# An eight-core graph, expert and slice-attention kernel: a rebuilt front, a stacked bf16 bias, decay rows by DMA, a new order of stages, and no dummy products in the second half

## The chip, the cores and the metric

One Trainium2 chip, all 8 cores, one program on each with its own sixteen graphs. The metric is device time in microseconds (us) of the slowest core. The kernel before took 310.75 us (median of 3 runs, 310.1 to 313.64).

## The reference, cut to what matters

`x` is 128 graphs of 64 nodes with 128 features. Four blocks follow one another, each added to x after a layer norm:

```python
x = x + gnn0(layernorm(x), adj)     # e = a1.Wh_i + a2.Wh_j, masked softmax over j, times Wh, elu
x = x + ffn0(layernorm(x))          # shared expert + 8 routed experts (top 2), 128 -> 512 -> 128, exact gelu, biases
x = x + gnn1(layernorm(x), adj)     # leaky relu scores, softmax over i, times h, gelu
x = x + ffn1(layernorm(x))          # slice attention: 64 slices x 8 heads, a two-way state-space scan over the slices
```

In `ffn0` the routed bias is `sum_e mask[s, e] * b2p[e]` plus the shared `b2s`. In `ffn1` each head's nodes are softly assigned to 64 slices, the slice tokens go through `zxbcdt = u @ in_w.T`, a causal convolution of 3 taps, `h = h * exp(dt * -exp(A_log)) + dt * B x` forwards and backwards, a gate with silu(z), an rms norm and `out_w`, and are spread back to the nodes.

## The kernel before, in words

A core has 16 graphs, 1024 rows, in 8 tiles of 128 rows (two graphs a tile), and two groups of 4 tiles. Matmuls that need precision split each operand in a bf16 high and low part and take three products.

The program is two blocks of five instruction streams (TensorE, ScalarE, VectorE, GpSimd, SyncE). Each stream is a list of named stages, and the order of each list is written out in a table, `FIRST_ORDER` and `LAST_ORDER`. A name with `'` is group 1, `A3-1` is the second half of group 0, `H-5` is expert 5. Streams are in order: a stage that waits holds all that stand behind it on its engine. All DMAs are issued by SyncE.

*First block.* A0 to A2: statistics and normalised `xh`. A3: transposes to `hT`. A4, A5: scores, mask, row maxima. E6, A6, A7, A8: exponentials, `wh`, transposed probabilities, products. A9 to A11: `z`, its elu and the sum to X. B11 to A15: second norm, h2T, `h2hi` and `h2lo`, the router's logits. A16, A17, R: routing, which ends in `mask`. Then the experts, nine with the shared one, for two groups: H (12 products of 512 columns), ScalarE's H (gelu twice for each of 4 banks, L700 and L701), L (VectorE, `g_lo`, L798), Y (48 products of 128 columns), T (added to X with `mask4`). W casts an expert's weights to `w_hi` on VectorE (L954) and subtracts to `w_lo` on GpSimd (L479); the two `w_stage` buffers are filled by SyncE when `w_lo` of the expert before the last is there. H-e waits for `w_lo` of e. A18, A19, M2: the mask transposed, times `b2`, added to X. P0 to P6 prepare the second block's weights; K0, K1 constants. Hot and Warm are dummy products on zeros. The C stages are the second graph layer of group 0, woven into group 1's experts (and group 1's into the second block).

*Second block.* Fa (logits and values of a tile, 6 products), Fe (softmax over slices), Fb (slice sums), Fc, Ft (transposes; Ft also moves `swp` to `swT` by 4 DMAs), DT, D1, D2, D3 (the time steps), X, Xs (convolution), DA (decay to R6), Z (the gate), Sx, Sm, Sa (scans, L1657 and L1659, `comb`, `K` L1669), Sb, Sy, Sc, Sd, Se, Sg (back to the nodes, out). In Sa two products of `sel6` (6 x 128) with `R6` (L1300) spread the decay rows over 128 partitions in PSUM, where the scans read them. Keep (L1234) is a dummy product of 512 columns on bank 5, whose result nobody reads.

## Time and profile before

| what | us |
|---|---|
| median of 3 timed runs | 310.75 |
| the profiled execution, whole time | 311.57 |
| its span on the slowest core (core 1) | 309.9 |
| spans of the eight cores | 304.8 to 309.9 |
| TensorE busy, of the span | 287.4 (93%) |
| VectorE busy | 243.2 (78%) |
| ScalarE busy | 200.5 (65%) |
| GpSimd busy | 107.5 (35%) |

The mean granted TensorE clock of core 1 is 0.982 of 2.4 GHz. An engine's busy time says how much of the span it worked, not what it waited for; that is read stretch by stretch. PE is TensorE, PEld its weight loads, DVE VectorE, ACT ScalarE, POOL GpSimd, SP SyncE.

### The profile page before, as it was taken

What the parts mean: (1) busy time and instruction counts of PE and PEld (TensorE: products, weight loads), DVE (VectorE), ACT (ScalarE), POOL (GpSimd) and SP (SyncE); (2) the same over time, 40 slices, a digit from 0 to 9 for tenths busy, and PEclk for the clock granted to TensorE, in tenths of its full rate; (3) what the DMA queues carried; (4) which work ended last, traced back from release to release, by engine and by line L of the source; (5) the groups of instructions that cost most, each with busy time, mean ns of one, the idle gap of its engine ahead of it and who ended that gap; (6) DMA issues with size and microseconds to landing.
All of it is one profiled execution on the core that took longest, in us unless ns stands there. A gap on an engine that the chain in (4) does not pass through costs nothing. (4 is left out here: it accounts for less than half of the span.)

```text
span 309.9 us, 7478 instructions; the slowest of 8 cores (304.8 to 309.9 us)
## 1 busy us (share of the span) xinstructions
PE 287.4 (93%) x2883; PEld 188.1 (61%) x2883; DVE 243.2 (78%) x606; ACT 200.5 (65%) x362; POOL 107.5 (35%) x124
## 2 busy tenths in 40 slices
PE   8889698799799999999699899999999999999996
PEld 3554466577377757886467556485655466766554
DVE  5586987998879868689988889975999985598520
ACT  1425996999879999999548357993245945223331
POOL 6152845065202100143433113247362135326220
PEclk9978999999799999999999999999999999999999
...
GB/s 103 153 217 144 68 206 171 124 72 102 2 0 2 2 1 3 2 2 34 0 2 37 36 0 36 53 56 22 3 0 19 0 9 2 0 3 3 1 56 82
DMA packets 17512, 14.16 MB, mean 46 GB/s; under 512 B 12410, under 2 KB 14339, under 8 KB 17476
## 3 DMA queue, kind: packets, MB, share of 16 engines
...
q8 instruction: 23, 0.38, 0.5%
...
## 5 line engine op out<-in xcount | busy, mean ns | idle before, releaser
L700 ACT ACTIVATE g_hi<-banks,b 128x512 bf16<-128x512 f32 x72 | 51.2, 711 | 4.9 <-PE banks L580 4.7
L798 DVE TENSOR_TENSOR g_lo<-banks,g_hi 128x512 bf16<-128x512 f32 x72 | 46.2, 683 | 10.1 <-ACT banks L701 9.6
L701 ACT ACTIVATE banks<-banks,b 128x512 f32<-128x512 f32 x72 | 49.6, 689 | 0.0
L591 PE MATMUL banks<-w_hi,g_hi 128*128 128x128 bf16 x288 | 49.2, 219 | 0.4 <-DVE X L807 0.3
L592 PE MATMUL banks<-w_lo,g_hi 128*128 128x128 bf16 x288 | 49.2, 219 | 0.0
L593 PE MATMUL banks<-w_hi,g_lo 128*128 128x128 bf16 x288 | 49.1, 219 | 0.0
L578 PE MATMUL banks<-h2hi,w_hi 128*128 128x512 bf16 x72 | 27.9, 387 | 3.9 <-DVE g_lo L798 3.7
L479 POOL TENSOR_TENSOR w_lo<-w_stage,w_hi 128x1024 bf16<-128x1024 f32 x9 | 19.2, 2130 | 30.9 <-DVE w_hi L954 29.6
L591 PEld LDWEIGHTS banks<-w_hi,g_hi 128*128 128x128 bf16 x288 | 28.2, 98 | 2.6 <-issue 1.0
L592 PEld LDWEIGHTS banks<-w_lo,g_hi 128*128 128x128 bf16 x288 | 28.2, 98 | 1.5 <-issue 0.3
L593 PEld LDWEIGHTS banks<-w_hi,g_lo 128*128 128x128 bf16 x288 | 28.2, 98 | 0.0
L580 PE MATMUL banks<-h2hi,w_lo 128*128 128x512 bf16 x72 | 28.0, 390 | 0.0
L579 PE MATMUL banks<-h2lo,w_hi 128*128 128x512 bf16 x72 | 27.9, 388 | 0.0
L546 POOL TENSOR_TENSOR inw_lo<-inw_stage,inw_hi 128x1168 bf16<-128x1168 f32 x4 | 9.6, 2402 | 43.4 <-ACT inw_hi L773 43.4
L1497 POOL TENSOR_TENSOR delta<-diag,dtm 128x512 f32<-128x512 f32 x16 | 19.1, 1214 | 10.8 <-DVE B L1659 10.8
L1505 POOL TENSOR_TENSOR sw<-em_d,rden_d 128x512 f32<-128x512 f32 x8 | 8.3, 1042 | 36.2 <-DVE rden_d L1558 32.2
L814 DVE SCALAR_TENSOR_TENSOR X<-banks,mask,X 128x128 f32<-128x128 f32 x64 | 17.9, 341 | 0.4
L1514 POOL TENSOR_TENSOR xd<-xtok,fd 128x512 f32<-128x512 f32 x8 | 10.0, 1249 | 20.0 <-DVE attT_c L1678 20.0
L1134 PE MATMUL banks<-UT_hi,inw_hi 128*128 128x512 bf16 x40 | 15.2, 379 | 0.4 <-DVE cv L1634 0.4
L1136 PE MATMUL banks<-UT_hi,inw_lo 128*128 128x512 bf16 x40 | 15.2, 379 | 0.0
L1135 PE MATMUL banks<-UT_lo,inw_hi 128*128 128x512 bf16 x40 | 15.2, 379 | 0.0
L578 PEld LDWEIGHTS banks<-h2hi,w_hi 128*128 128x128 bf16 x72 | 7.1, 99 | 13.0 <-issue 4.2
...
## 6 DMA issues: line engine op xcount, KB each, us to landing
w_stage<-in_experts SPq DMA_DIRECT2D x9, 512.0 KB, 6.2
...
wo_stage<-in_hy_outT SPq DMA_DIRECT2D x4, 256.0 KB, 4.3
...
adj_a<-in_adj SPq DMA_DIRECT2D x1, 256.0 KB, 3.3
W_x<-in_W_x SPq DMA_DIRECT2D x1, 256.0 KB
```

Of the source, the lines that this page charges most:

```text
L479: pool.tensor_tensor(m.w_lo[:, e, :], m.w_stage[e % 2][:], m.w_hi[:, e, :], ALU.subtract).then_inc(k_.w_lo, 1)
L578: pe.matmul(psH[k][:], m.w_hi[:, e, f], m.h2hi[:, at], start=True, stop=False)
L579: pe.matmul(psH[k][:], m.w_hi[:, e, f], m.h2lo[:, at], start=False, stop=False)
L580: pe.matmul(psH[k][:], m.w_lo[:, e, f], m.h2hi[:, at], start=False, stop=True).then_inc(c.hidden_ps, 1)
L591: pe.matmul(out, m.g_hi[e % 3][:, k, tok(t)], m.w_hi[:, e, d], start=(k == 0), stop=False)
L592: pe.matmul(out, m.g_hi[e % 3][:, k, tok(t)], m.w_lo[:, e, d], start=False, stop=False)
L593: last = pe.matmul(out, m.g_lo[e % 3][:, k, tok(t)], m.w_hi[:, e, d], start=False, stop=(k == FFC - 1))
L700: act.activation(m.g_hi[e % 3][:, k, :], psH[k][:], ACT.Gelu, bias=bias)
L701: act.activation(psH[k][:], psH[k][:], ACT.Gelu, bias=bias).then_inc(c.gelu, 1)
L798: dve.tensor_tensor(m.g_lo[e % 3][:, k, :], psH[k][:], m.g_hi[e % 3][:, k, :], ALU.subtract).then_inc(p.lo, 1)
L814: last = dve.scalar_tensor_tensor(x1, psY[(E9 * g + e) % 2][:, tok(t)].rearrange("p (t o) -> p t o", t=1), m.mask4[:, t, e - 1:e], x1, ALU ...
L1497: last = pool.tensor_tensor(by_head(m.delta[t % 2][d][:]), diag, spread(m.dtm[g % 2][:, t, d * HEADS:(d + 1) * HEADS]), ALU.mult)
```

## The change

1. *Front.* The dummy products of the first block are fewer and elsewhere (Hot 28 to 23, Warm 13 to 10); K1 is split, so that A4 waits for the first layer's vectors alone; adj of layer 0 is loaded by halves; X of group 1 is loaded eighth; ScalarE casts `w_hi` of experts 0 and 1 (a new stage W). The elu is taken apart: exp of `z` itself, `max(z, 0) + X` at once (B9), then `min(exp, 1) - 1` added. The second norm has its own statistics. W on GpSimd waits for `xh` of group 1 ahead of experts 1 and 2.
2. *Scores.* They are kept negated (`far - score`), so that one `min` reduction gives the bias of the exponential.
3. *Routed bias.* The mask and `b2` are stacked in three bf16 parts at partitions 0, 32 and 64 (hi, lo, hi against hi, hi, lo), and A18 and A19 are bf16 transposes and products.
4. *W_x.* P0 takes 4 products of 128 columns with all 128 rows for 8 of 64 columns with 64 rows.
5. *Decay rows.* D3 is one multiplication, DA one f32 transpose; `dAT` goes to a DRAM tensor and comes back as `dA_rows`, two DMAs of 64 partitions for a tile (Db), double-buffered. Sa leaves TensorE, and the scans read `dA_rows`.
6. *Order.* Both tables are new, without Keep in the second.

```diff
-    "tensor": """Hot-12 Hot-1 Hot-1 Hot-7 K1 A3-0 A3-1 A4-0 A4-1 A6-0 A6-1 A7-0 A7-1 A8-0 A8-1 Hot-5 Warm-0 P0-0 A14-0
+    "tensor": """Hot-8 K1-0 Hot-3 A3-0 A3-1 Hot-1 A4-0 A4-1 Hot-2 A6-0 A6-1 A7-0 Hot-1 A8-0 A7-1 A8-1 Hot-3 Warm-0 P0-0
...
-    return dve.scalar_tensor_tensor(buf.em[:, at, :], buf.keep[:, at, :], neg,
-                                    bank[:, columns(h, NODES)].rearrange("p (t c) -> p t c", c=NODES),
-                                    ALU.subtract, ALU.add)
+    return dve.tensor_tensor(buf.em[:, at, :], buf.far[:, at, :],
+                             bank[:, columns(h, NODES)].rearrange("p (t c) -> p t c", c=NODES), ALU.subtract)
...
-    return dve.tensor_scalar(buf.negmax[:, at], buf.rowmax[:, at], -1.0, None, ALU.mult)
+    return dve.tensor_reduce(buf.negmax[:, at], buf.em[:, at, :], AX_X, ALU.min)
...
             def W(_g, e):
-                pool.wait_ge(k_.w_hi, e + 1)
-                if e == 1:
-                    pool.wait_ge(s.normed2, 2)
-                elif e == 2:
+                if e < 2:
+                    pool.wait_ge(k_.w_first, e + 1)
+                else:
+                    pool.wait_ge(k_.w_hi, e - 1)
+                if e in (1, 2):
                     pool.wait_ge(s.normed, 2 * GROUPS)
...
                 for t in range(TPG):
-                    last = pe.transpose(bC[0:EXPERTS, tok(t)], m.mask[:, t, :], m.ident[:])
+                    last = pe.transpose(maskT_bank[:, tok(t)], m.mask3[:, t, :], m.ident_bf[:])
...
-                    last = pe.matmul(bC[:, tok(t)], m.maskT[:, tok(t)], m.b2[:], start=True, stop=True)
+                    last = pe.matmul(bC[:, tok(t)], m.maskT[:, tok(t)], m.b2_parts[:], start=True, stop=True)
...
+            def W(_g, e):
+                act.wait_ge(w_in[e % 2], 16)
+                act.copy(m.w_hi[:, e, :], m.w_stage[e % 2][:]).then_inc(k_.w_first, 1)
...
+                dve.tensor_copy(part(0), m.mask[:]).then_inc(b.parts, 1)
+                dve.tensor_copy(part(2), m.mask[:]).then_inc(b.parts, 1)
+                dve.wait_ge(b.parts, 3 * g + 1)
+                dve.tensor_tensor(part(1), m.mask[:], part(0), ALU.subtract).then_inc(b.parts, 1)
...
-                dve.wait_ge(s.z, upto(g, h))
-                dve.tensor_scalar(A.ez[:, at, :], A.z[:, at, :], 0.0, None, ALU.min).then_inc(s.zneg, halves(h))
...
+            def B9(g, h=None):
+                at, x = tiles_in(h), of_half(g, h)
+                dve.wait_ge(s.z, upto(g, h))
+                dve.scalar_tensor_tensor(X[:, x, :], A.z[:, at, :], 0.0, X[:, x, :], ALU.max, ALU.add).then_inc(s.relu, halves(h))
...
-                dve.scalar_tensor_tensor(A.z[:, at, :], A.z[:, at, :], 0.0, A.ez[:, at, :], ALU.max,
-                                         ALU.add).then_inc(s.elu, halves(h))
+                dve.tensor_scalar(A.ez[:, at, :], A.ez[:, at, :], 1.0, -1.0, ALU.min, ALU.add).then_inc(s.elu, halves(h))
...
-            def Sa(g, t):
-                T = TPG * g + t
-                pe.wait_ge(q.R6_in, 96 * g + 96)
-
-                if T == 0:
-                    pe.wait_ge(s.swp, TILES)
-                after(pe, s.scf, T)
-                after(pe, s.scb, T)
-                for d in range(2):
-                    last = pe.matmul(b_dA[d][:], m.sel6[:], m.R6[:, d * HEADS:(d + 1) * HEADS, t, :],
-                                     start=True, stop=True)
-                last.then_inc(s.dA_ps, 1)
...
-                dve.wait_ge(s.dA_ps, T + 1)
+                dve.wait_ge(dA_in[t % 2], 32 * (T // 2) + 32)
...
-                dve.tensor_tensor_scan(m.F[:, 1:DI + 1], b_dA[0][:], m.delta[t % 2][0][:], 0.0, ALU.mult,
+                dve.tensor_tensor_scan(m.F[:, 1:DI + 1], m.dA_rows[t % 2][:, 0, :], m.delta[t % 2][0][:], 0.0, ALU.mult,
...
+                rows = m.dA_dram[g].rearrange("b t d s -> (t d) b s")
+                sp.dma_start(rows, m.dAT[:].rearrange("p (b s) -> p b s", b=2)).then_inc(q.dA_out, 16)
+
+            def Db(g, t):
+                T = TPG * g + t
+                sp.wait_ge(q.dA_out, 16 * g + 16)
+
+                after(sp, s.scf, T - 1)
+                after(sp, s.scb, T - 1)
+                for b in range(2):
+                    row = m.dA_dram[g, b, t].rearrange("(o d) s -> o (d s)", o=1).to_broadcast([NODES, DTS * SLICES])
+                    sp.dma_start(m.dA_rows[t % 2][half_rows(b)].rearrange("p d s -> p (d s)"), row).then_inc(dA_in[t % 2], 16)
```

Three places of the program, by what each engine now issues in which order.

VectorE, from the second norm of group 0 to the routing, before (h2hi and h2lo are what the first expert waits for):

```order
L180 TENSOR_SCALAR veps_a<-mv_a 128x2
L190 TENSOR_SCALAR xh_a<-X,mv_a,rstd_a 128x128 x4
L168 BN_STATS stats_a<-X 128x6 x4
L898 CAST h2hi<-hT_a 128x256
L900 TENSOR_TENSOR h2lo<-hT_a,h2hi 128x256
L898 CAST h2hi<-hT_a 128x256
L900 TENSOR_TENSOR h2lo<-hT_a,h2hi 128x256
```

and now:

```order
L180 TENSOR_SCALAR veps<-mv 128x2
L993 TENSOR_SCALAR wa<-ones,banks 128x64 x2
L190 TENSOR_SCALAR xh_a<-X,mv,rstd 128x128 x4
L919 CAST h2hi<-hT_a 128x256
L921 TENSOR_TENSOR h2lo<-hT_a,h2hi 128x256
L919 CAST h2hi<-hT_a 128x256
L921 TENSOR_TENSOR h2lo<-hT_a,h2hi 128x256
```

The statistics of group 1, which wait for the second half of X, no longer stand between `xh` and `h2hi`; two columns of `wa` do, ahead of `xh`.

TensorE, at the start of the second block, before (L1134 to L1136 are Fa, L252 is C3', L1234 is Keep):

```order
L1136 MATMUL banks<-wfx_hi,h3lo 128x512
L1234 MATMUL banks<-h3hi 128x512 x4
L1134 MATMUL banks<-weff_hi,h3hi 128x512
L1135 MATMUL banks<-weff_lo,h3hi 128x512
L1136 MATMUL banks<-weff_hi,h3lo 128x512
L1134 MATMUL banks<-wfx_hi,h3hi 128x512
L1135 MATMUL banks<-wfx_lo,h3hi 128x512
L1136 MATMUL banks<-wfx_hi,h3lo 128x512
L252 MATMUL banks<-ident,xh_c 128x128 x4
L1234 MATMUL banks<-h3hi 128x512 x7
```

and now, from the end of the third Fa:

```order
L1158 MATMUL banks<-wfx_hi,h3lo 128x512
L1193 MATMUL banks<-fx,sw 64x65 x16
L247 MATMUL banks<-ident,xh_c 128x128 x4
L1193 MATMUL banks<-fx,sw 64x65 x16
L206 MATMUL banks<-hT_c,wa 64x256 x2
L210 MATMUL banks<-wa,hT_c 64x64 x8
```

Three Fa follow one another with nothing between, and C3' has moved behind Fb-0.

SyncE, in the second block, before (R6 is written six times for each group):

```order
L1708 DMA CS<-xs4 64x512
L1729 DMA swT10<-swp0 64x4x64 x4
L1729 DMA swT11<-swp1 64x4x64 x4
L1718 DMA R6<-dAT 1x64x64 x6
L1708 DMA CS<-xs4 64x512
L1718 DMA R6<-dAT 1x64x64 x6
L1729 DMA swT12<-swp0 64x4x64 x4
```

and now:

```order
L1715 DMA dA_dram<-dAT 64x2x64
L1725 DMA dA_rows0<-dA_dram 64x1024 x2
L1736 DMA swT10<-swp0 64x4x64 x4
L1725 DMA dA_rows1<-dA_dram 64x1024 x4
L1725 DMA dA_rows0<-dA_dram 64x1024 x2
L1709 DMA CS<-xs4 64x512
L1715 DMA dA_dram<-dAT 64x2x64
L1725 DMA dA_rows0<-dA_dram 64x1024 x2
L1742 DMA out_x<-X 128x128
L1736 DMA swT11<-swp1 64x4x64 x4
```

The four DMAs to `dA_rows1` are tiles 1 and 3; those of tile 2 stand behind them.

## Rows read from the trace of the kernel before

**Rows 1.** Windows, core 1; columns as in their first line, busy us and instructions.

```profile
core 1: us, PE busy (x) PEld busy (x) DVE busy (x) ACT busy (x) POOL busy (x), PEclk, DMA share, GB/s
28.20:149.30 121.10, 111.25 (x1212) 79.96 (x1212) 103.40 (x263) 111.24 (x197) 40.79 (x30) 0.99 0.18 51
151.10:177.00 25.90, 23.69 (x253) 15.56 (x253) 22.87 (x66) 15.35 (x32) 8.24 (x14) 1.00 0.13 22
177.00:307.60 130.60, 128.46 (x1288) 78.53 (x1288) 97.30 (x201) 64.64 (x109) 47.62 (x52) 1.00 0.10 20
```

**Rows 2.** Timeline of the front: start, us, engine, line, what [idle before <-releaser].

```profile
1.25 6.74 PE L665 MATMUL banks<-zeros 128*128 128x512 bf16 x21 [1.25 <-DVE zeros L957]
...
5.60 1.28 DVE L190 TENSOR_SCALAR xh_a<-X,mv_a,rstd_a 128x128 f32<-128x128 f32 x4 [0.80 <-POOL rstd_a L185]
...
8.19 0.63 PE L617 MATMUL banks<-ident,xh_a 128*128 128x128 f32 x4
...
10.90 0.40 ACT L731 ACTIVATE p_a<-em_a,negmax_a 128x128 f32<-128x128 f32 x1 [1.62 <-DVE negmax_a L222]
...
13.36 0.69 DVE L954 CAST w_hi<-w_stage 128x1024 bf16<-128x1024 f32 x1 [1.76 <-DMA w_stage<-in_experts]
...
14.13 2.13 POOL L479 TENSOR_TENSOR w_lo<-w_stage,w_hi 128x1024 bf16<-128x1024 f32 x1 [7.88 <-DVE w_hi L954]
...
14.40 0.42 DVE L863 TENSOR_TENSOR z_a<-banks,rden_a 128x256 f32<-128x256 f32 x1
...
14.86 1.54 DVE L866 TENSOR_SCALAR ez_a<-z_a 128x256 f32<-128x256 f32 x1
...
16.77 1.52 DVE L866 TENSOR_SCALAR ez_a<-z_a 128x256 f32<-128x256 f32 x1
...
21.82 1.28 DVE L190 TENSOR_SCALAR xh_a<-X,mv_a,rstd_a 128x128 f32<-128x128 f32 x4 [0.46 <-POOL rstd_a L185]
...
23.75 0.80 ACT L751 COPY hT_a<-banks 128x256 f32<-128x256 f32 x2 [0.96 <-PE banks L649]
...
25.98 0.87 DVE L168 BATCH_NORM_STATS2 stats_a<-X 128x6 f32<-128x128 f32 x4 [2.88 <-DMA X<-in_x]
...
28.22 0.39 PE L578 MATMUL banks<-h2hi,w_hi 128*128 128x512 bf16 x1
...
34.66 0.38 PE L578 MATMUL banks<-h2hi,w_hi 128*128 128x512 bf16 x1
```

**Rows 3.** Groups of instructions: casts and bias, 28.2 to 149.4 us; bf16 transposes, whole span.

```profile
L773 ACT CAST inw_hi<-inw_stage 128x1168 bf16<-128x1168 f32 x2 | 2.4, 1190 | 0.0
L602 PE MATMUL banks<-ident,mask 128*8 128x128 f32 x8 | 1.2, 272 | 0.0
L608 PE MATMUL banks<-b,maskT 9*128 9x128 f32 x16 | 2.3, 283 | 0.0
L1241 PE MATMUL banks<-ident_bf,dparts 128*48 128x128 bf16 x8 | 0.8, 223 | 0.0
```

**Rows 4.** DMA issues: count, KB each, median us to landing.

```profile
w_stage<-in_experts SPq DMA_DIRECT2D x9, 512.0 KB, 6.2
...
X<-in_x SPq DMA_DIRECT2D x1, 256.0 KB, 12.0
```

**Rows 5.** Waits of TensorE, 28.2 to 149.3 us: total, times, longest.

```profile
PE banks L578 <- DVE g_lo L798: 3.7, 3, 2.1
PE banks L617 <- DVE xh_a L190: 3.0, 1, 3.0
```

**Rows 6.** Window of the slow clock, core 1, columns as in rows 1.

```profile
80.00:84.00 4.00, 4.00 (x15) 1.63 (x14) 3.51 (x8) 3.56 (x7) 0.00 (x0) 0.57 0.01 4
```

**Rows 7.** Groups of TensorE: the dummies of the second block, the decay products.

```profile
L1234 PE MATMUL banks<-h3hi 128*128 128x512 bf16 x24 | 6.3, 379 | 0.0
...
L1300 PE MATMUL banks<-R,sel 6*128 6x512 bf16 x16 | 4.8, 379 | 0.0
```

**Rows 8.** Durations min/median/max in ns of K and of delta.

```profile
L1669 DVE TENSOR_TENSOR K<-comb,Gm x8: 691/692/1415, 218.8 to 289.7; 128x512 f32<-128x512 f32 x8
...
L1497 POOL TENSOR_TENSOR delta<-diag,dtm x16: 1037/1042/1526, 207.2 to 280.4; 128x512 f32<-128x512 f32 x16
```

More of the change, by code:

```diff
@@ L338, in C4 @@
         dve.wait_ge(m.loads.adj1, 16)
-        dve.tensor_scalar(C.keep[:], C.adj[:, tiles_of(g), :], 0.0, NEG1, ALU.is_gt, ALU.mult).then_inc(v.mask, 1)
+        dve.tensor_scalar(C.far[:], C.adj[:, tiles_of(g), :], 0.0, NEG1, ALU.is_le, ALU.mult).then_inc(v.mask, 1)
     def C5(g):
@@ L393, in first_layers @@
     p = m.space.sems("bp", "lo")
-    k_ = m.space.sems("k", "zeros zeroed identity ones preset wa scaled rank step w0 w1 w_hi w_lo")
+    k_ = m.space.sems("k", "zeros zeroed identity ones preset wa scaled rank step w0 w1 w_first w_hi w_lo")
     psH, psY, bA, bC = m.bank[0:4], m.bank[4:6], m.bank[6], m.bank[7]
     w_in = [k_.w0, k_.w1]
+    maskT_bank = bC[0:96, 0:GW // 2].bitcast(BF16)
     def a_bank(h):
@@ L435, in P0 @@
             def P0(_g, _k):
+                sp.wait_ge(k_.preset, 1)
                 for dst, src in m.small:
```

304 lines of the change are left out of this document (155 added, 149 removed).

## The prediction

> **What bounds the kernel now.** I read the busy time by stretch first, because an average over the whole program would mix stages with different limits [rows 1]. TensorE is the first suspect in each. From the first expert product (28.2 us) to the last (149.3) it is busy 111.25 of 121.1 us, but ScalarE is busy 111.24 there as well, so this stage has two engines at their limit. From 177 us to the last product TensorE is busy 128.5 of 130.6 us and VectorE only 97.3: here TensorE alone sets the time, and a product that goes is worth its own length. Between 151.1 and 177 us TensorE is busy 23.69 of 25.9 us, but part of that is dummies, and VectorE (22.87) is what moves the work on. What stands ahead of 28.2 us is a chain of waits, and it is read in the timeline [rows 2]: the first transposes at 8.19 us start when 21 dummies end, though their input was written from 5.60 us on; two tensor_scalars of VectorE (L866) take 1.54 and 1.52 us; and at 25.98 us VectorE comes out of a wait for the second half of X, while the copy of h2T, on which the first expert waits, was done at 24.55.
>
> **The front.** Four terms, each a piece of one chain that ends with the first expert product at 28.22 us.
>
> (a) 21 dummies and four small products stood ahead of A3; now 11 dummies and one. The 21 took 6.74 us, 0.32 each [rows 2], so ten fewer end 3.2 us earlier, at about 4.8. Then xh binds: VectorE began it at 5.60 and wrote its first half in half of 1.28 us, so 6.2 us. Gain 8.19 - 6.2 = 2.0 us. GpSimd's added presets stand ahead of its first power, where two of its mask steps were taken out, so I count no change there.
>
> (b) ScalarE now casts w_hi of expert 0 between its copies of hT and the exponentials. A cast of this kind took 1.19 us for 1168 columns [rows 3], and it waits for a load of 512 KB that was the thirteenth in the queue, and whose cast on VectorE could begin only at 13.36 us [rows 2]. It is now the seventh, half of adj and six small loads gone from ahead of it. I take 0.5 us lost; the bounds are 0 (it lands while ScalarE is idle anyway) and 3.6 (it lands as late as before: cast to 14.5, and the exponentials, which began at 10.90, 3.6 us late).
>
> (c) From the first z at 14.40 us to xh at 21.82 was 7.42 us, with the two slow L866 in it. They go; in their place stand max-and-add on X, one tensor_scalar and one add for each half, plus the statistics' last steps of group 1 and two wa. Eight instructions of z's width at its 0.42 us make 3.4, four statistics at the 0.87 us of four, and thirteen small ones at an estimated 0.13: VectorE's row is 5.9 us long. Gain 1.5 us; bounds -0.8 (the new tensor_scalars run as slowly as L866, 1.1 us more each) and 3.1 (the two L866 whole).
>
> (d) X of group 1 was the 28th load, landing 12.0 us after its issue [rows 4]; it is now the eighth, and its statistics stand ahead of z, where VectorE waits for TensorE anyway. So h2hi and h2lo need not queue behind it: 26.85 - 24.55 = 2.3 us; bounds 1 and 2.9 (the wait noted in front of it).
>
> Sum: 2.0 - 0.5 + 1.5 + 2.3 = 5.3 us, range 1 to 8. From there to the second expert I count no gain: 28.22 to 34.66 was 6.4 us [rows 2], and although xh of group 1 now comes before the routing's steps, w_lo of expert 1 waits for it on GpSimd, and VectorE's next short steps meet that subtraction (2.13 us, as the first one [rows 2]).
>
> **The expert stage.** The routed bias was four f32 transposes (1.2 us for both groups) and f32 products (2.3 us); it becomes four blocks of four bf16 products, and a block of four such took 0.4 us [rows 3]: 3.5 - 1.6 = 1.9 us less on TensorE. VectorE gets three small copies per group and one less reduction step: even. Against it, two casts of inw that ScalarE did while idle in the front now lie in the stage: 2.4 us [rows 3] on an engine 92% busy; I count half, 1.2. TensorE idles 9.9 us in the stage [rows 1], 3.7 for g_lo and 3.0 for xh [rows 5], and after one such wait its mean granted clock is 0.57 from 80 to 84 us, that is 1.2 GHz for most of it, which costs 1.7 us [rows 6]. The order is new throughout and the weights are asked for sooner, so I let 2.5 of these 11.6 us return; bounds -3 (a worse order) and 8. Net gain 1.9 + 2.5 - 1.2 = 3.2 us.
>
> **The start of the second half.** 24 dummies go. They are 6.3 us busy [rows 7], all in slots where TensorE would wait for VectorE or ScalarE, so I count 0. What they cover is the clock: the granted clock was 1.00 (2.4 GHz) here, and without them TensorE works 23.69 - 6.3 = 17.4 of 25.9 us. If the clock fell to 1.2 GHz for the stretch, 34.8 us of work would stand in it, 8.9 too many; below, half of that is the rival.
>
> **The dense stretch.** Each tile had a pair of products (L1300) that spread the decay rows: 0.60 us a pair by the busy time [rows 7], of which some 0.07 overlaps the next product; 8 x 0.53 = 4.3 us. Four bf16 transposes per group become one f32: 0.2 us together. In their place a tile gets two DMAs of 256 KB. The trace has no broadcast; the nearest row is w_stage, 512 KB in 6.2 us [rows 4]. SyncE issues the rows of tile 3 only after the scans of tile 1, and those of tile 2 behind them. From the end of tile 1's scans to tile 2's, VectorE has comb, K, Sy-0, Fb-3', Sm-2, Fc-3', Sm-3, Sc-0 and Sy-1, about 8.8 us by the stage lengths seen before, and TensorE has DT', Sd-0, Sc-1, X-0' and X-1' between the two Sb, 10.8 us; a pair at 6.2 + 6.2 would be 1.6 us late for TensorE. The 6.2 is a median among other loads; I count 0, bounds 0 to 3. Gain 4.5 us.
>
> The scans also read the rows from SBUF and no longer from PSUM. What that can do stands in the trace: K (L1669, both inputs in SBUF) mostly took 0.69 us and at worst 1.42, and a delta of GpSimd 1.04 and at worst 1.53 [rows 8], each where the two lay side by side. If each of 16 scans waits for one GpSimd operation of about 1 us, VectorE gets 16 us more in a stretch where it has 33 idle; I count 0, and up to 3 us for the late ones. The Trainium skill (SBUF — State Buffer, Who interferes with whom) says that a VectorE instruction with two SBUF inputs and a GpSimd instruction that reads SBUF exclude each other, the later one waiting for the whole of the earlier; by that rule both engines lengthen at every scan that meets a delta or an xd. The trace agrees for K (1.42 us); no row shows it for a scan.
>
> **Sum.** 5.3 + 3.2 + 0 + 4.5 = 13.0 us off the profiled execution's 311.57 (span 309.9, the rest around it): 298.6. The median of the three timed runs is 310.75, 0.8 lower, which gives 297.8; I say 298.
>
> **Rivals.**
> *ScalarE holds the expert stage.* For: 111.24 us busy of 121.1, with two casts added. Against: it idled nearly 10 us there. Then only the front's 5.3 less 2.4 arrives at the stage's end, plus 4.5 later: 311.6 - 7.4 = 304.2.
> *The clock falls after 151 us.* For: the fall after 80 us came behind an idle time of 2.1 us [rows 5, 6], and between the halves there is one of 1.8 (149.3 to 151.1). Against: there the clock held in spite of it, ahead of the first dummy. Half of 8.9 us lost: 303.0.
> *The broadcasts set the pace of the second half: slower than before.* Place: the scans of the six tiles whose rows may be fetched only when an earlier tile's scans are done. Up to 8.8 us per tile it is hidden, beyond that each us is paid six times; 13.0 us are used up at 11.0 us per tile. A queued load of 256 KB did take 12.0 us [rows 4]: 6 x 3.2 = 19.2 us, so 317.8. Against: the queue was full then, and later it is nearly empty (share 0.10 [rows 1]).
> *The front's gain isn't there* (b at its 3.6, c at -0.8): 298.6 + 3.1 + 2.3 = 304.0; it stays faster.
>
> **How the numbers follow.** Forecast 0.60, ScalarE 0.15, the clock 0.10, the front 0.08, broadcasts 0.05, the rest 0.02. About 1% (3.1 us) is what a measurement of this kernel can tell from no change, so faster means under 307.6. The first holds nearly all of the forecast and most of the next three (two of them together would be near 308): 0.88. Same 0.06, slower 0.06. Range: below, the front at 8, and 6 of the expert stage's idle time, 298.6 - 2.7 - 6 = 290; above, one rival and part of another, 307.
>
> **What would show it.** Right: A3 near 6 us, the first expert product at 22 to 24 us with no wait for X ahead of h2hi, no L866 of 1.5 us; the last expert product at 139 to 142 us; the clock at 1.00 where the dummies were; from there to the end 4 to 5 us less than the 158.8 us before. Wrong: ScalarE idle on its load ahead of the exponentials; a row of 1.2 GHz after the start of the second half; VectorE's scans waiting for dA_rows, with TensorE idle ahead of Sb; more idle time in the expert stage than 9.9 us.

## The result and the profile after

The changed kernel took 301.25 us (median of 4 runs, 300.55 to 304.98), against 310.84 for the kernel before on the same chip (310.1 to 313.64): a ratio of 0.971, 95% interval 0.966 to 0.976. That is 3.3 us above the 298 of the prediction. The profiled execution took 301.52 us, 299.8 of it span, and core 1 is the slowest core again. Where a stage's length is given "with the clock held", it is read on a core whose granted clock is 1.00 over that stretch. While e_sel and e_hot ran, the granted clock was lowered for long stretches (e_sel on both dies, e_hot on one), so these two have no ratio with an interval.

The windows of core 1 after the change, in the stretches of [rows 1] (columns as there; the third one is the pause between the halves):

```profile
0.00:25.60 25.60, 19.52 (x115) 10.40 (x116) 15.74 (x77) 9.14 (x26) 11.09 (x32) 0.93 0.65 166
25.60:140.00 114.40, 106.69 (x1205) 77.72 (x1203) 97.26 (x262) 112.72 (x199) 38.74 (x25) 1.00 0.18 59
140.00:142.90 2.90, 0.00 (x0) 0.00 (x0) 1.13 (x4) 0.00 (x0) 1.15 (x1) 1.00 0.00 0
142.90:169.50 26.60, 19.25 (x228) 13.13 (x228) 22.74 (x65) 15.24 (x32) 10.02 (x16) 1.00 0.13 30
169.50:297.50 128.00, 123.27 (x1266) 77.32 (x1266) 97.58 (x190) 64.46 (x109) 49.18 (x50) 1.00 0.20 51
```

Set beside [rows 1] this gives the account of the whole change:

| stretch, core 1 | before | after | gained | forecast |
|---|---|---|---|---|
| up to the first expert product | 28.2 | 25.6 | 2.6 | 5.3 |
| expert stage | 121.1 | 114.4 | 6.7 | 3.2 |
| pause between the halves | 1.8 | 2.9 | -1.1 | none |
| start of the second half | 25.9 | 26.6 | -0.7 | 0 |
| dense stretch | 130.6 | 128.0 | 2.6 | 4.5 |

The five add up to 10.1 us, which is the difference of the two profiled executions (311.57 - 301.52), where the forecast had 13.0. The total came within 3 us of it, but the terms did not: two are about half of what was said, one is double, one of 0 came at -0.7, and one was not there.

The timeline of the front, core 1 (start, us, engine, line, what [idle before <-releaser]):

```profile
6.15 0.38 PE L614 MATMUL banks<-ident,xh_a 128*128 128x128 f32 x2
...
9.64 1.04 ACT L763 CAST w_hi<-w_stage 128x1024 bf16<-128x1024 f32 x1 [2.04 <-DMA w_stage<-in_experts]
...
10.59 0.40 ACT L729 ACTIVATE p_a<-em_a,negmax_a 128x128 f32<-128x128 f32 x1
...
14.10 0.42 DVE L882 TENSOR_TENSOR z_a<-banks,rden_a 128x256 f32<-128x256 f32 x1 [0.62 <-PE banks L639]
...
20.47 0.69 POOL L185 TENSOR_TENSOR rstd<-veps,minus_half 128x2 f32<-128x2 f32 x1 [0.96 <-DVE veps L180]
...
21.76 0.42 DVE L993 TENSOR_SCALAR wa<-ones,banks 128x64 f32<-128x64 f32 x2 [1.37 <-PE banks L674]
22.10 1.11 DVE L190 TENSOR_SCALAR xh_a<-X,mv,rstd 128x128 f32<-128x128 f32 x4
```

Beside [rows 2]: the first transposes moved from 8.19 to 6.15 us as forecast, but the first exponential only from 10.90 to 10.59, because ScalarE stood for 2.04 us on the load of the expert's weights. z moved from 14.40 to 14.10, and xh of the second norm came even later, 22.10 for 21.82: `rstd` was there at 21.16, but VectorE first had to write two columns of `wa`, and waited 1.37 us for their product. Only behind xh does the change gain: 3.5 us to the first expert product where there were 6.4. On core 7, with the same z (14.10) and the clock held, xh is 1.7 us earlier, because the product that `wa` waits for stands behind P0 and dummies, which there ran at full clock:

```profile
20.09 0.43 DVE L993 TENSOR_SCALAR wa<-ones,banks 128x64 f32<-128x64 f32 x2 [0.20 <-PE banks L674]
20.43 1.11 DVE L190 TENSOR_SCALAR xh_a<-X,mv,rstd 128x128 f32<-128x128 f32 x4
```

The granted clock on core 1 and core 2 (window rows; PEclk is the third number from the end):

```profile
core 1: us, PE busy (x) PEld busy (x) DVE busy (x) ACT busy (x) POOL busy (x), PEclk, DMA share, GB/s
12.00:14.90 2.90, 1.47 (x10) 0.85 (x9) 1.70 (x8) 1.83 (x10) 1.95 (x2) 1.00 0.91 156
14.90:18.30 3.40, 3.40 (x10) 1.80 (x11) 2.53 (x13) 1.70 (x3) 1.01 (x1) 0.50 0.92 298
```

```profile
core 2: us, PE busy (x) PEld busy (x) DVE busy (x) ACT busy (x) POOL busy (x), PEclk, DMA share, GB/s
...
141.90:148.70 6.80, 5.27 (x13) 1.42 (x12) 5.92 (x18) 2.73 (x6) 2.09 (x3) 0.50 0.00 0
```

TensorE worked half of the 2.9 us ahead of 14.9 us on core 1, and then was at 1.2 GHz (cores 2 and 4 worked only 1.4 of the 3.0 us from 12 us on, and their clock held, so such idle pieces do not always end in a fall); on core 2 it stood still for the pause between the halves, and then was at 1.2 GHz. Core 5, whose clock never fell, had its first expert product at 23.85 us, 1.8 us ahead of core 1, though its first transposes came 0.7 us later (6.86). The time is that of the slowest core, so a fall on any one of eight cores counts.

The kernel before did not hold the clock in the front either. Its rows on core 1 and on core 5:

```profile
20.00:22.00 2.00, 2.00 (x11) 2.00 (x11) 1.47 (x11) 0.38 (x1) 0.91 (x2) 0.50 0.80 197
```

```profile
21.00:24.00 3.00, 3.00 (x16) 2.88 (x15) 2.03 (x11) 1.16 (x1) 1.38 (x2) 0.50 0.86 201
```

All eight of its cores were at 1.2 GHz from 19 to 22 us on, two of them for 6.8 us (core 1 is one), five for 10.2 and core 5 for 13.7. After the change three cores were, for 3.4 us each.

The pause between the halves, GpSimd's timeline on core 1, and the waits of TensorE in the dense stretch (total, times, longest):

```profile
137.70 1.16 POOL L545 TENSOR_TENSOR wo_lo<-wo_stage,wo_hi 128x512 bf16<-128x512 f32 x1 [5.35 <-ACT wo_hi L784]
141.44 1.15 POOL L545 TENSOR_TENSOR wo_lo<-wo_stage,wo_hi 128x512 bf16<-128x512 f32 x1 [2.58 <-DVE X L816]
```

```profile
PE banks L1208 <- DVE U L1576: 1.0, 1, 1.0
PE banks L1382 <- DVE X L1696: 0.9, 1, 0.9
PE banks L1326 <- DVE K L1670: 0.8, 1, 0.8
```

The wait of 2.58 us between two subtractions is the stage Z0, which clears the first half's semaphores, 51 of them now and 38 before (the clears run from 137.75 to 141.30 us, the first of them beside the first subtraction); the last subtraction then ends last and holds the block's end. In the dense stretch TensorE idles 4.7 us where it idled 2.1, most of it on VectorE. What VectorE met there, a scan that begins while GpSimd is at xd (timeline, core 1):

```profile
218.27 1.20 POOL L1520 TENSOR_TENSOR xd<-xtok,fd 128x512 f32<-128x512 f32 x1
```

```profile
218.48 2.07 DVE L1658 TENSOR_TENSOR_SCAN F<-dA_rows,delta 128x512 f32<-128x512 f32 x1
220.47 1.19 DVE L1660 TENSOR_TENSOR_SCAN B<-dA_rows,delta 128x512 f32<-128x512 f32 x1
```

The first scan ends 1.1 us after xd has ended (219.47), as if it had waited for it; its usual length is 1.2 us. Five of the 16 scans took 1.56 to 2.07 us, 3.3 us more than at 1.20 each. And the DMAs (count, KB, median us to landing):

```profile
dA_rows<-dA_dram SPq DMA_DIRECT2D x16, 256.0 KB, 4.4
```

### The profile page after: what moved, and what is told of

Its sections match the earlier page's. It is cut to its first block and busy times, and to the rows that moved or that the text cites. A ratio compares the mean times of both kernels' runs of the same rounds, so it can differ in the third digit from the quotient of the medians.

```text
span 299.8 us, 7356 instructions; the slowest of 8 cores (296.6 to 299.8 us)
## 1 busy us (share of the span) xinstructions
PE 268.7 (90%) x2813; PEld 178.6 (60%) x2813; DVE 234.7 (78%) x597; ACT 201.6 (67%) x364; POOL 110.2 (37%) x124
## 5 line engine op out<-in xcount | busy, mean ns | idle before, releaser
L800 DVE TENSOR_TENSOR g_lo<-banks,g_hi 128x512 bf16<-128x512 f32 x72 | 46.7, 684 | 10.2 <-ACT banks L699 9.9
L698 ACT ACTIVATE g_hi<-banks,b 128x512 bf16<-128x512 f32 x72 | 53.8, 747 | 0.3
L699 ACT ACTIVATE banks<-banks,b 128x512 f32<-128x512 f32 x72 | 52.2, 725 | 0.0
L572 PE MATMUL banks<-h2hi,w_hi 128*128 128x512 bf16 x72 | 27.3, 380 | 4.1 <-DVE g_lo L800 4.1
L585 PEld LDWEIGHTS banks<-w_hi,g_hi 128*128 128x128 bf16 x288 | 28.2, 98 | 3.9 <-issue 1.7
L586 PEld LDWEIGHTS banks<-w_lo,g_hi 128*128 128x128 bf16 x288 | 28.2, 98 | 1.3
L587 PEld LDWEIGHTS banks<-w_hi,g_lo 128*128 128x128 bf16 x288 | 28.2, 98 | 0.0
L573 PE MATMUL banks<-h2lo,w_hi 128*128 128x512 bf16 x72 | 27.3, 379 | 0.0
L574 PE MATMUL banks<-h2hi,w_lo 128*128 128x512 bf16 x72 | 27.3, 379 | 0.0
L1503 POOL TENSOR_TENSOR delta<-diag,dtm 128x512 f32<-128x512 f32 x16 | 18.1, 1157 | 12.9 <-DVE B L1660 9.5
L1520 POOL TENSOR_TENSOR xd<-xtok,fd 128x512 f32<-128x512 f32 x8 | 11.3, 1409 | 21.6 <-DVE attT_c L1679 14.4
L545 POOL TENSOR_TENSOR wo_lo<-wo_stage,wo_hi 128x512 bf16<-128x512 f32 x4 | 4.8, 1198 | 28.4 <-ACT wo_hi L784 25.8
## 6 DMA issues: line engine op xcount, KB each, us to landing
X<-in_x SPq DMA_DIRECT2D x2, 128.0 KB, 2.4
adj_a<-in_adj SPq DMA_DIRECT2D x2, 128.0 KB, 4.3
```

The lines of the kernel that those rows point to most:

```text
L572: pe.matmul(psH[k][:], m.w_hi[:, e, f], m.h2hi[:, at], start=True, stop=False)
L573: pe.matmul(psH[k][:], m.w_hi[:, e, f], m.h2lo[:, at], start=False, stop=False)
L574: pe.matmul(psH[k][:], m.w_lo[:, e, f], m.h2hi[:, at], start=False, stop=True).then_inc(c.hidden_ps, 1)
L585: pe.matmul(out, m.g_hi[e % 3][:, k, tok(t)], m.w_hi[:, e, d], start=(k == 0), stop=False)
L586: pe.matmul(out, m.g_hi[e % 3][:, k, tok(t)], m.w_lo[:, e, d], start=False, stop=False)
L587: last = pe.matmul(out, m.g_lo[e % 3][:, k, tok(t)], m.w_hi[:, e, d], start=False, stop=(k == FFC - 1))
```

## The experiments

Twelve kernels ran. Nine are the changed kernel with one edit, e_hot and e_best are the changed kernel with several, and e_before_nokeep is the kernel before with one; tables of stage names are the two order tables.

**The cast of expert 0 behind the copies of wh (e_w0).**

```diff
-    "scalar": """K0 A3-0 A3-1 W-0 E6-0 A6-0 E6-1 A6-1 A7-0
+    "scalar": """K0 A3-0 A3-1 E6-0 A6-0 E6-1 A6-1 W-0 A7-0
```

> The changed kernel with one stage moved: ScalarE casts w_hi of expert 0 behind its second copy of wh, not ahead of the exponentials. Theory (the cast costs more than the 0.5 us that the forecast gave it): in the changed kernel ScalarE sat idle 2.04 us for this load and the first exponential began at 10.59 us, though its input was there at 8.67. Then the first exponential starts near 8.7, the first z (14.10) near 12.5, and with everything else as it was the first expert product stands about 1.5 us earlier, at 24.1. Rival (the front's end is set by the wait for K1-1 behind the dummies, and not by the exponentials): z is earlier, but xh of the second norm still starts near 22.1 and the first expert product stays at 25.6 within 0.5; time unchanged, ratio to the kernel before 0.971.

Measured: ratio 0.976 (0.971 to 0.982). The timeline of core 1, where the clock held:

```profile
8.56 0.40 ACT L729 ACTIVATE p_a<-em_a,negmax_a 128x128 f32<-128x128 f32 x1 [1.10 <-DVE negmax_a L217]
...
10.64 1.05 ACT L763 CAST w_hi<-w_stage 128x1024 bf16<-128x1024 f32 x1
11.59 0.55 ACT L737 ACTIVATE attT_a<-banks 64x128 f32<-64x128 f32 x2
11.84 2.12 POOL L471 TENSOR_TENSOR w_lo<-w_stage,w_hi 128x1024 bf16<-128x1024 f32 x1 [4.42 <-ACT w_hi L763]
12.19 0.71 PE L639 MATMUL banks<-wh_a,attT_a 128*128 128x128 f32 x4 [1.71 <-ACT attT_a L737]
```

The exponential starts 2.0 us earlier, as the theory said, and z at 13.01 instead of 14.10. But the cast now stands ahead of attT, for which TensorE waits 1.71 us, and w_lo now lies beside VectorE's steps on z. From the first transposes (5.92) to the first expert product (23.20) it is 17.3 us, on core 5 of the changed kernel 17.0; on the four cores whose clock held it is 17.2 to 18.4. So the cast's 2 us are real, and moving it here only moved them. The clock fell in the front on four cores, and the time was theirs.

**K1 of the second layer behind the transposes (e_k1).**

```diff
-        Warm-1 K1-1 Warm-2 A14-0 A14-1 Hot-1
+        Warm-1 Warm-2 A14-0 A14-1 K1-1 Hot-1
...
-        A12-1 K1-1 A13-0 A13-1 A15-0 A15-1 A16
+        A12-1 A13-0 A13-1 A15-0 A15-1 K1-1 A16
```

> The changed kernel with K1 of layer 1 moved: TensorE issues its two small products behind the second norm's transposes, and VectorE writes the two wa behind h2lo, not ahead of xh. Theory (term c of the forecast failed because xh of the second norm waits for wa, and wa for a product that stands behind P0 and dummies): xh starts at 20.4 instead of 22.10, its second half at 21.2, the first expert product at 24.6 instead of 25.61, and the whole program is 1.0 us shorter (ratio 0.968). Rival (TensorE is held until 22.3 anyway by its own queue, P0 and Warm): the transposes start at 22.3 to 22.7 as before, 0 to 0.4 us gained.

Measured: ratio 0.978 (0.972 to 0.985). On core 7, clock held, it is 16.5 us from the first transposes (7.02) to the first expert product, in the changed kernel 16.9 on the same core: 0.4 us gained, the most that the rival allows, though not by its mechanism, since the transposes do start earlier. xh begins at 19.56 (20.43 in the changed kernel) and h2lo is done at 22.78 (23.39), and then the dummies stand ahead of the first expert product:

```profile
22.62 1.04 PE L663 MATMUL banks<-zeros 128*128 128x512 bf16 x4
...
23.50 0.38 PE L572 MATMUL banks<-h2hi,w_hi 128*128 128x512 bf16 x1
```

Here too the slowest core is one whose clock fell (core 2 from 14 to 25 us, first expert product at 27.94), so the gain never reached the time.

**Z0 ahead of P5-3, and between P5-3 and P6-2 (e_z0, e_z0b).** The first line with + is e_z0, the second e_z0b.

```diff
-        W-8 P5-0 P5-1 P0-1 P0-2 C1 P6-1 P5-2 P4-0 C10 P5-3 P6-2 Z0 P6-3
+        W-8 P5-0 P5-1 P0-1 P0-2 C1 P6-1 P5-2 P4-0 C10 Z0 P5-3 P6-2 P6-3
+        W-8 P5-0 P5-1 P0-1 P0-2 C1 P6-1 P5-2 P4-0 C10 P5-3 Z0 P6-2 P6-3
```

> The changed kernel with one stage of GpSimd moved: Z0, which clears the semaphores of the first block, stands ahead of P5-3, so nothing but two subtractions is left at the block's end. Theory (the break between the halves grew from 1.84 to 2.97 us because Z0 stands between P6-2 and P6-3, 2.58 us of it, and P6-3 then ends last): GpSimd's last subtraction moves ahead of the last addition to X, the break is 1.8 to 2.0 us, and 1.0 us is gained (ratio 0.968). Rival (the block's end is set by VectorE's last additions at 141.1 and the barrier behind them, whatever GpSimd does): break unchanged at 2.9 to 3.0, no gain.

> The changed kernel with Z0 of GpSimd between P5-3 and P6-2 (ahead of P5-3 it made the break 1.5 us long instead of 3.0, but held P5-3, whose stage buffer ScalarE then waited for, and the expert stage became 1.4 us longer). Theory: here GpSimd has nothing to do from 130.5 to 135.9 us, so the 51 clears are hidden; the expert stage stays at 114.3 us on a core whose clock holds, the break is 1.5 us, the whole program 1.5 us shorter, and because TensorE stands still for less time no core falls to 1.2 GHz at 141 to 150 us (in the changed kernel and the first variants 13 of 32 cores did, with the break of 1.5 us none of 8). Rival: the clears wait for the last experts wherever they stand, and the break stays at 3.0.

Measured: e_z0 0.973 (0.968 to 0.979), e_z0b 0.967 (0.962 to 0.973). The windows, e_z0 on core 4 (expert stage and pause) and then e_z0b on core 7 (all four stretches):

```profile
24.32:139.89 115.57, 106.75 (x1205) 77.77 (x1203) 98.66 (x262) 112.44 (x199) 39.92 (x26) 1.00 0.20 58
139.89:141.38 1.49, 0.00 (x0) 0.03 (x1) 1.13 (x5) 0.04 (x1) 0.04 (x2) 1.00 0.00 0
```

```profile
23.10:137.37 114.27, 106.67 (x1205) 77.74 (x1203) 97.24 (x262) 112.55 (x199) 39.25 (x26) 1.00 0.19 59
137.37:138.86 1.49, 0.00 (x0) 0.03 (x1) 1.13 (x4) 0.04 (x1) 0.68 (x3) 1.00 0.00 0
138.86:166.76 27.90, 20.56 (x235) 13.63 (x236) 23.85 (x66) 15.57 (x32) 9.98 (x16) 1.00 0.13 30
166.76:292.25 125.49, 121.70 (x1261) 76.75 (x1259) 97.23 (x189) 64.01 (x108) 49.19 (x50) 1.00 0.21 52
```

(The third stretch runs to the first product of X here, 1.3 us further than in the table above.) The pause falls from 2.97 to 1.49 us in both. In e_z0 the expert stage pays 1.4 us for it, since P5-3 is late; in e_z0b it pays nothing. So Z0's place is the pause's growth, shown. The second part of the theory holds as well: over all the variants of the changed kernel, with a pause of 2.5 to 3.0 us the clock fell between 140 and 151 us on 34 of 64 cores (27 of 56 without e_sel, whose clock was lowered there already), with 1.5 us on none of 32. In the kernel before, with and without its dummies, the pause was 1.5 to 1.9 us, and it fell on none of 16. The ratio of e_z0b lies below that of the changed kernel, but their intervals overlap; the stage rows, not the ratio, carry this reading.

**24 dummies put back, and taken out of the kernel before (e_keep, e_before_nokeep).**

```diff
-    "tensor": """Fa-0 Fa-1 Fa-2 Fb-0 C3' Fb-1 C4' Fc-0 Ft-0 C6' Fa-3 Ft-1 Fc-1 Fb-2 C8' Ft-2
-        Fb-3 Fc-2 Ft-3 C12' Fc-3
+    "tensor": """Fa-0 Keep-4 Fa-1 Fa-2 Keep-2 Fb-0 C3' Keep-2 Fb-1 C4' Keep-2 Fc-0 Ft-0 C6' Fa-3 Keep-2 Ft-1 Fc-1 Fb-2 C8' Keep-3 Ft-2
+        Fb-3 Keep-2 Fc-2 Ft-3 Keep-4 C12' Keep-3 Fc-3
```

> The changed kernel with 24 dummy products of 512 columns put back on TensorE between the products of the second half's start, in the slots where it waits. Theory of the forecast (they cost and give nothing there): the stretch from the first product of the second half to the third tile group's Fa stays at 26.6 us, within 0.5, and the ratio at 0.971; the granted clock is 1.00 with or without them. Rival A (they kept the clock up on the cores that the profile of core 1 does not show: core 2 of the changed kernel fell to 1.2 GHz from 141.9 to 148.7): no core falls there, and the spans of the cores draw together by up to 1 us. Rival B (they stand in the way of real products): up to 6.3 us slower in that stretch, ratio up to 0.99.

> The kernel before with nothing changed but the 24 dummy products of the second block taken out. Theory of the forecast (they lie in idle slots and cost nothing; the clock holds without them): the stretch from the first product of the second half to the first X stays at 27.2 us within 0.3, the ratio at 1.00. Rival A (some of them delay real products: put into the changed kernel they made this stretch 1.5 us longer): 0.5 to 1.5 us shorter. Rival B (the clock falls without them): a core at 1.2 GHz between 150 and 177 us, 1.7 us or more longer, ratio up to 1.01.

Measured: e_keep 0.980 (0.974 to 0.985), e_before_nokeep 1.001 (0.997 to 1.005). The start of the second half, first e_keep on core 4 (27.91 us in the changed kernel on core 5), then the kernel before and the kernel before without dummies, both on core 0:

```profile
141.26:170.66 29.40, 25.12 (x259) 16.02 (x260) 24.16 (x67) 15.56 (x32) 9.98 (x16) 1.00 0.12 28
```

```profile
149.24:176.42 27.18, 25.00 (x258) 16.03 (x259) 23.94 (x67) 15.66 (x32) 8.21 (x14) 1.00 0.13 21
```

```profile
148.90:176.00 27.10, 20.71 (x234) 13.60 (x235) 23.74 (x67) 15.68 (x32) 8.20 (x14) 1.00 0.12 21
```

In the old order the dummies cost 0.1 us (27.2 on most cores with them, 26.9 to 27.4 without), so the forecast's 0 stands, and rivals A and B of e_before_nokeep fall. In the new order, where I placed them, they cost 1.5 us, which is a matter of my placing. They did not keep the clock: in e_keep it fell on four cores, 0.7 to 1.3 us behind the pause and ahead of the first dummy. They may have shortened the falls, 3.4 us on each of the four; without dummies 22 of 30 such falls lasted 6.8 us. A fall cost 1.1 us at most in this stretch (29.0 us instead of 27.9, e_k1 on core 2).

**Four casts from ScalarE to VectorE (e_act), and the products of the bias five times (e_bias5).** In e_act the stage P5 leaves ScalarE's table and stands in VectorE's behind L-4, L-6, L-0' and L-1'.

```diff
-                act.copy(m.inw_hi[:, k, :], m.inw_stage[k % 2][:]).then_inc(w.inw_hi, 1)
+                dve.tensor_copy(m.inw_hi[:, k, :], m.inw_stage[k % 2][:]).then_inc(w.inw_hi, 1)
```

```diff
-                for t in range(TPG):
-                    last = pe.matmul(bC[:, tok(t)], m.maskT[:, tok(t)], m.b2_parts[:], start=True, stop=True)
+                for _ in range(5):
+                    for t in range(TPG):
+                        last = pe.matmul(bC[:, tok(t)], m.maskT[:, tok(t)], m.b2_parts[:], start=True, stop=True)
```

> The changed kernel with the four casts of inw (1.2 us each, 4.8 us) moved from ScalarE to VectorE. Theory (ScalarE is the engine that sets the expert stage now: it is idle only 1.7 us of 114.3, TensorE 7.6): the stage gets shorter by 2 to 4 us, from 114.3 to about 111.5, TensorE's idle time falls below 5, and the ratio goes to 0.962. Rival (TensorE's chain with VectorE's g_lo sets it, and ScalarE is only full because its instructions follow each other): the stage stays at 114.3 within 0.5, or grows by up to 3 us because VectorE's casts lie ahead of g_lo and the additions to X.

> The changed kernel with each of A19's products of the bias issued five times instead of once: 32 products of 0.06 us more, 1.8 us of work that changes nothing, which is what the f32 form of the bias cost more. Theory of the forecast (a product less on TensorE is worth its length in the expert stage): the stage is 1.8 us longer, 116.1 on a core whose clock holds. Rival (ScalarE sets the stage, so TensorE's work fits in its idle time): 0 to 0.6 us longer, and TensorE's idle time falls from 7.6 to about 6.

Measured: e_act 0.988 (0.982 to 0.995), e_bias5 0.977 (0.972 to 0.983). The expert stage with the clock held, e_act on core 6, and e_bias5 on core 3:

```profile
23.70:141.46 117.76, 105.82 (x1190) 77.69 (x1203) 102.77 (x266) 108.92 (x195) 38.73 (x25) 1.00 0.20 57
```

```profile
24.09:139.24 115.15, 108.23 (x1237) 79.49 (x1235) 96.92 (x262) 112.87 (x199) 38.75 (x25) 1.00 0.19 59
```

ScalarE was relieved of 4.8 us, and the stage grew by 3.5, from 114.3 to 117.8 (to 119.4 on the four cores where the clock fell between 80 and 89 us, behind the same stall): the 2 to 4 us that the theory expected from a lighter ScalarE did not come, though its busy time is 112.7 of 114.4 us. One stall makes up the growth, 3.75 us of TensorE at 76 us, and the cause is in the timelines of GpSimd and VectorE on core 6:

```profile
73.58 2.40 POOL L540 TENSOR_TENSOR inw_lo<-inw_stage,inw_hi 128x1168 bf16<-128x1168 f32 x1 [0.70 <-DVE inw_hi L986]
```

```profile
73.63 2.40 DVE L953 TENSOR_TENSOR hit<-rw,top 128x32 f32<-128x32 f32 x1
...
77.51 0.19 DVE L956 TENSOR_TENSOR hit<-hit,key 128x32 f32<-128x32 f32 x1
```

A routing step of 32 columns, some 0.2 us by itself as the last row (a step of the same kind and size), took 2.40 us beside GpSimd's subtraction of 2.40, and g_lo of the next expert stood behind it. Without that stall the stage would be at 114.0 (117.76 - 3.75), so even then the 4.8 us are worth 0.3 at most; that figure is worked out, not run, and VectorE, which took the casts on (102.8 us busy for 97.3), may hide a part of what ScalarE gave. So the run does not show alone which engine sets the stage. In e_bias5 1.8 us of products, 1.5 of busy time, cost 0.9 us, between theory and rival.

**xd waits for the scans (e_xd).** The later kernel waits for K instead.

```diff
                 pool.wait_ge(s.fd, T + 1)
+                pool.wait_ge(s.scb, T + 1)
                 after(pool, s.y2, T)
```

> The changed kernel with one wait added on GpSimd: xd of a tile is computed only when both scans of that tile are done. Theory (the scans that read decay rows from SBUF lose time beside a GpSimd instruction: 5 of 16 took 1.56 to 2.07 us instead of 1.20, 3.3 us together, four of them beside xd): the scans beside xd are back at 1.20 to 1.22, xd at 1.04 to 1.46, TensorE's idle time after the start of the dense stretch falls by about 1 us, and the dense stretch from 125.5 us on a core whose clock holds to 124.5. Rival (those scans have slack and TensorE's waits come from elsewhere): the scans are short again, but the stretch stays at 125.5 within 0.3. Second rival (xd is then late for the addition behind Sb): 1 to 2 us longer.

Measured: ratio 0.985 (0.980 to 0.991). Durations min/median/max in ns of the forward scan and of K, core 2:

```profile
L1659 DVE TENSOR_TENSOR_SCAN F<-dA_rows,delta x8: 1212/1218/1554, 201.6 to 276.5; 128x512 f32<-128x512 f32 x8
```

```profile
L1671 DVE TENSOR_TENSOR K<-comb,Gm x8: 691/1413/1415, 205.1 to 279.6; 128x512 f32<-128x512 f32 x8
```

One scan of 16 is still slow (1.55, beside GpSimd's sw). But xd, released by the scan, now meets K, whose median went from 0.69 to 1.41 us. The dense stretch is 127.0 us instead of 125.5 on this core and 126.7 on two more; on the other five the clock fell between 242 and 249 us, and it is 128.4. The contention moved by one instruction, and xd is later: the second rival.

**Two products of 512 columns back ahead of Sb (e_sel).** Their result is overwritten by Sb.

```diff
+                for _ in range(2):
+                    pe.matmul(b_y[:], m.ident_bf[0:6, :], m.inw_hi[0:6, 0, 0:DI], start=True, stop=True)
                 for h in range(HEADS):
```

> The changed kernel with two products of 6 rows and 512 columns put back ahead of each tile's Sb on TensorE, where the decay products stood; their result is overwritten by Sb, and the scans still take the rows from the DMAs. Theory of the forecast (each such product is worth its own length less a little overlap, 0.27 us): 16 of them make the dense stretch 4.3 us longer, 129.8 instead of 125.5 us on a core whose clock holds. Rival (the scans, the DMAs and VectorE now set part of this stretch, and TensorE's 3.8 us of idle time take some of the products in): 2.5 to 3.5 us longer.

Measured: 309.91 us (median of 4) beside 312.91 for the kernel before on that chip. The dense stretch on core 7, clock held:

```profile
176.05:304.43 128.38, 126.37 (x1277) 77.88 (x1275) 97.33 (x189) 64.19 (x108) 50.14 (x50) 1.00 0.20 51
```

16 products add 4.7 us of busy time (121.7 to 126.4) and 2.9 us of length. The rival's range holds; in this order a pair is worth 0.36 us, not 0.53.

**Eight more dummies in the front (e_hot), and all together (e_best).** Both have Z0 between P5-3 and P6-2. In e_best K1-1 moves as in e_k1, and xd waits for K.

```diff
-        Hot-2 A6-0 A6-1 A7-0 Hot-1 A8-0
+        Hot-2 A6-0 A6-1 Hot-6 A7-0 Hot-3 A8-0
```

```diff
-        Warm-1 K1-1 Warm-2 A14-0 A14-1 Hot-1 A15 Hot-4 H-0
+        Warm-1 Warm-2 A14-0 A14-1 K1-1 Hot-1 A15 Hot-1 H-0
```

> The changed kernel with Z0 between P5-3 and P6-2 (which alone gave 0.967) and eight more dummy products in the front, six behind A6-1 and two more behind A7-0, where TensorE waits for ScalarE up to 2 us. Theory (the slowest core is one whose clock fell to 1.2 GHz between 12 and 15 us, behind those waits; its first expert product stands at 25.5 to 28.3 us, against 23 to 24 on the others): no core falls there any more, the first expert product is at 23 to 24.5 us on all, the spans of the cores lie within 1.5 us of each other, ratio 0.960. Rival (the fall has another cause, and the dummies stand in the way): the falls stay, and each us of dummies on a core at 1.2 GHz comes on top; first expert product up to 1 us later, ratio 0.970.

> Three parts that are read in three different stretches. (1) Z0 between P5-3 and P6-2, and the eight dummies of the front (break 1.5 us, no fall of the clock at 12 to 15 us: both seen). (2) Front: K1 of layer 1 behind the second norm's transposes on TensorE and behind h2lo on VectorE, and one dummy instead of four ahead of the first expert product. The move alone gave 0.4 us, because the four dummies then ended last; with them gone theory expects 1.0 to 1.3 us more than the changed kernel between the first transposes and the first expert product (15.7 instead of 17.0 us on a core whose clock holds); rival: TensorE then stands idle in the front, the clock falls, and the product comes later. (3) Dense stretch: xd of a tile waits for K of that tile (waiting for the scans only moved the contention on to K, 1.41 instead of 0.69 us in seven of eight, and the stretch grew by 1.2 us). Theory (contention between xd and VectorE costs this stretch): scans 1.20, K 0.69 in most tiles, 125.5 or up to 1 us less. Rival (xd's lateness is what costs): the stretch is 0.5 to 2 us longer than 125.5. Together: ratio 0.960, spans of the cores within 1.5 us of each other.

Measured: e_hot 302.07 us (median of 6) beside 312.91 for the kernel before on that chip, 0.965 without an interval. The first expert product is at 22.9 to 24.7 us on all eight cores, and on none does the clock fall in the front. The front of core 0:

```profile
0.00:24.73 24.73, 21.06 (x123) 11.61 (x124) 15.82 (x77) 9.24 (x26) 10.98 (x32) 1.00 0.68 171
```

Counted over the kernels with the changed front, the clock fell between 7 and 21 us on 37 of 80 cores; with the eight dummies on none of 16 (e_hot and e_best). The single kernels without them lie between none of 8 (e_z0) and 6 of 8 (e_bias5). On the die whose clock was not lowered the four spans were 295.1 to 296.2 us.

e_best took 303.96 us, ratio 0.977 (0.973 to 0.981), worse than e_z0b. Its dense stretch on core 2:

```profile
168.14:242.40 74.26, 69.42 (x725) 41.38 (x723) 64.52 (x136) 42.75 (x68) 27.01 (x29) 1.00 0.17 41
242.40:245.80 3.40, 3.29 (x8) 1.17 (x9) 1.48 (x2) 2.55 (x6) 1.51 (x4) 0.50 0.06 12
245.80:297.86 52.06, 50.90 (x529) 34.59 (x527) 28.28 (x51) 18.33 (x35) 14.84 (x19) 1.00 0.25 66
```

That is 129.7 us, not 125.5. K is back at 0.69 in seven of eight, but a wait holds the whole of GpSimd's queue: at the last tile of group 0 GpSimd stood 14.6 us for K, the deltas and the norm's power behind xd came late, ScalarE waited 4.9 us for that power, and TensorE 2.7 us for ScalarE, at 239.8 us. Behind that wait the clock fell on all eight cores (the second row). In the front, the first transposes and the first expert product lie 16.8 us apart (core 2), where 17.0 were before and 15.7 expected, and with one dummy instead of four ahead of the first expert the clock fell at 28 to 31 us on six of eight cores, where it fell on none with four. Neither theory of its two new parts came true. The dense stretch is 4.2 us longer, where the rival had 0.5 to 2; and in the front the clock fell as the rival said, but behind the first expert product, which did not come later (22.7 to 23.8 us).

## Why the prediction was right or wrong

*The front, 5.3 forecast, 2.6 measured.* (a) was right: the transposes at 6.15. (b) failed: the 0.5 for the cast was 1.7 (2.0 gained at the transposes, 0.3 left at the exponential), inside its bounds of 0 and 3.6, and e_w0 shows ScalarE free 2.0 us sooner without it. (c) failed on the core that counts: z to xh was to shrink from 7.4 to 5.9 us and became 8.0 on core 1, 6.3 on core 7, where the clock held. The row's length was nearly right, 6.3 with a wait of 0.2 us in it; what it waits for on core 1 was not in the sum, K1-1's product on TensorE behind P0 and the dummies, which came late behind the fall of the clock (a wait of 1.4 us). (d) was right, at its upper bound: xh to the first expert went from 6.4 to 3.5, 2.9 instead of 2.3.

What no step of the front had is the clock, before or after. In the kernel before, the front ran at 1.2 GHz from 19 to 22 us on, on every core: there the first expert product stood 0.8 to 3.1 us behind the last h2lo on seven cores, held by TensorE's own queue, and only core 1, on which the forecast was made, waited for h2lo and thus for X. I took fewer dummies as so much time saved, and the clock now fell in the front on three of eight cores, on core 1 among them, whose first expert product is 1.8 us behind core 5's. So the falls became fewer and shorter, and core by core the first expert product came 2.6 to 6.8 us sooner. From core 1 before to cores 5 and 7 after, which held the clock, the front gained 4.3 to 4.4 us (28.22 to 23.85 and 23.94), not 5.3. What of the gains on the other cores belongs to the clock was not isolated. That the falls that are left come from the idle slots is supported by e_hot, which fills them, and not proved: e_z0 had none without the dummies.

*The expert stage, 3.2 forecast, 6.7 measured.* The mechanisms that were named came, and the sizes were off. 4.6 of the 6.7 are busy time (111.25 to 106.69), in which the bias has its 1.9 and the clock, at 1.00 throughout, most of the rest; 2.1 are idle time. The casts on ScalarE, at 1.2 in the sum, cost nothing that shows (e_act, where VectorE has them instead), and the bias is worth about half of its length (e_bias5). The larger part is that the kernel before was itself uneven: its core 6 took 115.9 us for the stage, where core 1, on which the forecast was made, took 121.1:

```profile
28.42:144.33 115.91, 110.80 (x1213) 79.40 (x1211) 98.46 (x255) 109.43 (x195) 40.36 (x30) 0.99 0.17 53
```

Of core 1's 5.2 us more, 4.7 are idle time (9.8 against 5.1, length less busy time): the wait for xh is 3.0 us and those for g_lo are 3.7 [rows 5], where core 6 has 0.3 and 1.6. The changed kernel takes 114.2 to 114.8 on all eight. So the new order alone is worth some 1.7 us, and the rest is a disturbance of the slowest core that no longer happens. (In e_before_nokeep, which has the same first block, cores 0 to 3 took 115.8 to 122.2 us.) What in the order removes it was not isolated.

*The pause, no term, -1.1.* The order of GpSimd's stages showed Z0 move from ahead of P6-2 to behind it, and I did not price it. e_z0b gives the 1.5 us back.

*The start of the second half, 0 forecast, -0.7.* The dummies cost 0.1 in the old order, so their 0 was right. The 0.7 belongs to the new order; which stage makes it was not tried. The rival of the falling clock came true in part: not for want of the dummies, but behind the longer pause, on one core in this profile.

*The dense stretch, 4.5 forecast, 2.6 measured.* The step that failed is "8 x 0.53", each pair of products at its length. With the clock held on both sides the stretch went from 129.1 (core 0) to 125.5, 3.6 us gained, and e_sel, which puts the products back, costs 2.9. TensorE's idle time grew by 2.6 us, most of it in waits for VectorE, of which 0.8 us is the wait for K, behind the scans. By the Trainium skill (SBUF — State Buffer, Who interferes with whom) a VectorE instruction with two SBUF inputs and a GpSimd instruction that reads SBUF exclude each other; the trace agrees for the scans (2.07 us beside xd) and for a step of 32 columns (2.40 us beside inw_lo). I counted this as 0 with bounds to 3. The slow scans add up to 3.3 us on VectorE, but how much of that reaches the time is not shown: both runs that moved xd away from them made the stretch longer. On core 1 alone come 1.0 us more: its rows for tile 4 landed 6.3 us after issue, not 4.5 as on core 5, and VectorE waited 2.56 us for them (0.75 on core 5). The other broadcasts hid as forecast, 4.4 us each in the median; the rival in which they pace the half did not occur.

The time missed by 3.3 us and stayed within the range; that it did owes something to errors that cancel, +3.5 in the expert stage against -2.7, -1.1, -0.7 and -1.9.
